# A graph layer on one core: the second sweep's new row formed in one VectorE pass, from a second mixing product on TensorE

## The chip, the core and the metric

The kernel runs on one core of one Trainium2 chip. The metric is the device time of one execution in microseconds (us). The core has TensorE (PE, matrix products into eight PSUM banks), VectorE (DVE), ScalarE (ACT), GpSimd (POOL) and SyncE (SP, which here only issues transfers). Each engine works through its own list of instructions in order; semaphores tie the lists together. Sixteen DMA engines move data between HBM and SBUF.

## The reference, cut to what matters

50,000 nodes have rows x of 256 numbers (C = 256). With xn the row-wise layer norm of x, the layer is

```
agg   = segment_sum(embed[node_type][src] * filter(edges), dst)
gnn   = concat(xn, agg) @ W_comb + b_comb
q     = softmax over each head's 32 channels of (rmsnorm(xn) @ Wq) * scale
mix   = rmsnorm((context^T q) @ w_out + b_out, g_out) + xn
x1    = x + gnn + mix
out   = x1 + ffn(layernorm(x1)) + layernorm(x1)    # ffn only for the half of the rows with the largest weights
```

The context is one 32 x 32 matrix per head, the same for all rows. It is folded with w_out and b_out into one 128 x 256 matrix `g_f`, so that a row's mixing product is o = q_row @ g_f, and the mixing part of x1 is o / rms(o) * g_out. Everything else of x1 (x, the gnn part and xn) is called s_b below, so x1 = o * (1/rms(o)) * g_out + s_b.

## The kernel before

**Sweeps.** 98 blocks of 512 rows are walked three times. The first sweep (to about 870 us) normalises, builds the context and adds edge messages into a table in HBM. The second sweep (about 876 to 1832 us) computes x1 for each block. Then the rows for the feed-forward part are chosen, and the third sweep (from about 2070 us) applies it.

**The second sweep** is written as a software pipeline (`step_b` in each engine's list, `run_steps`): in step s an engine works on several blocks of different ages. Steps 8 to 91 are a hardware loop whose body is four steps, so there is a branch every fourth step. A block has 512 rows as 4 groups (J = 4) of 128 partitions x 256 numbers. Names: `psum[k]` is a PSUM bank (`bank` in the profile), all SBUF scratch is `area`.

What each engine does in step s, in its order:

- SP: loads x, the gather indices and the split normalised rows of block s+3, once `u_ready` says that block s-1 has left the ring of four; stores the output of block s-6.
- POOL: two gathers of block s (indirect DMAs with add, L641, which put the edge sums on top of x), the softmax scaling of block s-1 (L651), the other two gathers of block s.
- PE: the q product of block s-1 (24 matmuls with `wq_s`), the mixing product of block s-3 (4 f32 matmuls with `g_f`), the gnn product of block s-1 (24 matmuls with `wc_s`), 4 transposes of q of block s-2 (L1572). The profile shows an f32 matmul as two records, and all of them through the helper at L1424.
- ACT: log and exp of the variances (L788, L790), copy of the transposed q of block s-3 out of PSUM (L796), exp of block s-1 (L801), squares of x1 of block s-5 (L808), squares of the mixing product of block s-3 straight from PSUM (L816), the layer norm of block s-6 into the output buffer (L826).
- DVE: maximum and subtraction for the softmax of block s-1 (L1115, L1118), s_b of block s-2 (L1127, four passes, with three small Newton steps L1194, L1197, L1200 between), sum and reciprocal of block s-1 (L1137, L1139), then for block s-4 the new row: L1147 multiplies the mixing product in PSUM by 1/rms and by `gout_r` (g_out on every partition) into x1, and L1166 adds s_b to x1 in place and sums the row; then L1206 (`weigh`), the dot product of x1 with the router's weights, and the inputs of the next variances (L1177, L1178).

**PSUM and its waits.** The mixing product of a block stays in PSUM from the product in step s-3 until L1147 one step later, so it has two pairs of banks that blocks take in turn: `MIX = (6, 0)`, banks 6 and 7 or 0 and 1. PE's next product into a pair waits for `mix_used`, which L1147 raises. ACT waits for `mix_ready` before L816.

**Where the x1 step stands.** L1166 waits for `mix_used` of its own block (the same engine's L1147), since it rewrites what L1147 wrote; L1206 waits for `x1_ready`, which L1166 raises. ACT's L808 waits for `x1_ready` as well.

## Time and profile before

| | |
|---|---|
| runs without profile, us | 3112.2, 3113.51 (median), 3114.91 |
| profiled execution, us | 3115.65 |
| its span, us | 3113.9 |
| second sweep, first gather's issue to last, us from the span's start | 880.9 to 1789.8 |
| busy share of the span | PE 81%, DVE 79%, POOL 59%, ACT 50% |
| busy share in the 40 slices of the second sweep's middle | DVE 9 tenths or more, PE 7, POOL 7, DMA 8 to 9 |

Shares of the span mix three sweeps with different limits; only the second sweep is touched by the change, so the rows further down are taken from it. In the profile a busy time is that of the engine's own records; an idle time is put down to what ended it.

### The profile page before, as it was taken

What the parts mean: (1) busy time and instruction counts of PE and PEld (TensorE: products, weight loads), DVE (VectorE), ACT (ScalarE), POOL (GpSimd) and SP (SyncE); (2) the same over time, 40 slices, a digit from 0 to 9 for tenths busy, and PEclk for the clock granted to TensorE, in tenths of its full rate; (3) what the DMA queues carried; (4) which work ended last, traced back from release to release, by engine and by line L of the source; (5) the groups of instructions that cost most, each with busy time, mean ns of one, the idle gap of its engine ahead of it and who ended that gap; (6) DMA issues with size and microseconds to landing.
All of it is one profiled execution on the core that took longest, in us unless ns stands there. A gap on an engine that the chain in (4) does not pass through costs nothing.

```text
span 3113.9 us, 72086 instructions
## 1 busy us (share of the span) xinstructions
PE 2533.6 (81%) x17324; PEld 1857.5 (60%) x17324; DVE 2459.6 (79%) x8413; ACT 1552.3 (50%) x4183; POOL 1828.8 (59%) x1496
## 2 busy tenths in 40 slices
PE   5599999999977777777777722659999999999998
PEld 1366666666656666666666612436666666666666
DVE  7588888888859999999999977646666766766764
ACT  0477677777727777777777740023322322332331
POOL 1366666666567777777777810046565566665563
PEclk7699999999989999999999955579999999999999
DMA  8866656655568989999899840023233232232231
GB/s 262 100 170 171 173 169 169 170 169 169 155 163 217 225 224 220 226 227 219 223 225 224 211 86 0 0 48 78 73 76 76 71 78 76 70 79 75 71 80 46
DMA packets 336447, 433.27 MB, mean 139 GB/s; under 512 B 179629, under 2 KB 257774, under 8 KB 336254
## 3 DMA queue, kind: packets, MB, share of 16 engines
q1 hardware_dynamic: 204382, 290.33, 30.2%
q0 software_dynamic: 106624, 128.86, 22.4%
q10 hardware_dynamic: 25376, 13.31, 2.3%
q8 instruction: 30, 0.49, 0.1%
q14 instruction: 35, 0.29, 0.0%
HBM read 251.42 MB, written 155.23 MB: 131 GB/s over the span
## 4 chain that ended last, share of the span: by engine, by line
PE 41%; DVE 30%; issue 16%; DVEq 4%; DMA 4%; ACT 4%; POOL 0%; ACTq 0%; SPq 0%; POOLq 0%
PE bank L1424 40%; DVE area L1147 4%; DVE area L1166 4%; DVE area L1206 3%; ACT area L755 2%; DVE area L1127 2%; DVE area L1115 2%; DVE area L1137 2%; DVE area L957 2%; DVEq L454 2%; DMA area<-area 2%; DMA slot_tab<-area 1%; DVEq L453 1%; PE bank L1466 1%; DVE area L1269 1%
## 5 line engine op out<-in xcount | busy, mean ns | idle before, releaser
L641 POOL DMA_INDIRECT area<-agg_tab,area x392 | 613.7, 1566 | 116.9 <-issue 104.9
L841 ACT ACTIVATE area<-bank,b_c 128x512 f32<-128x512 f32 x392 | 269.5, 687 | 721.4 <-PE bank L1424 721.4
L1424 PE MATMUL bank<-area,w_s 128*128 128x512 bf16 x2352 | 520.4, 381 | 40.0 <-DMA area<-area 37.5
L1424 PE MATMUL bank<-w_s,area 128*128 128x256 bf16 x4704 | 521.4, 273 | 0.0
L1424 PEld LDWEIGHTS bank<-w_s,area 128*128 128x128 bf16 x4704 | 460.3, 98 | 63.5
L672 POOL DMA_INDIRECT area<-layer_out,area x196 | 206.6, 1054 | 455.6 <-issue 224.6
L1424 PEld LDWEIGHTS bank<-area,w_s 128*128 128x128 bf16 x2352 | 227.8, 98 | 321.7 <-issue 46.5
L1424 PE MATMUL bank<-g_f,area 128*128 128x256 f32 (+1 forms) x784 | 236.1, 454 | 207.4 <-ACT area L796 207.4
L1424 PE MATMUL bank<-area 128*128 128x256 f32 (+5 forms) x1678 | 335.0, 318 | 69.0 <-DVE area L915 26.3
L1424 PEld LDWEIGHTS bank<-area 128*128 128x128 f32 (+3 forms) x1678 | 247.4, 167 | 140.4 <-issue 65.4
L1424 PEld LDWEIGHTS bank<-g_f,area 128*128 128x128 f32 (+1 forms) x784 | 166.8, 224 | 248.0 <-issue 116.4
L1424 PE MATMUL bank<-wc_s,area 128*128 128x256 bf16 (+1 forms) x2352 | 280.5, 277 | 35.0 <-DVE area L1127 35.0
L1424 PEld LDWEIGHTS bank<-wc_s,area 128*128 128x128 bf16 (+1 forms) x2352 | 229.3, 100 | 97.7 <-DVE area L1127 63.3
L608 POOL DMA_INDIRECT agg_tab<-area x98 | 159.3, 1625 | 214.0 <-issue 186.2
L1372 DVE TENSOR_TENSOR area<-area 128x512 bf16<-128x512 f32 x392 | 271.4, 692 | 13.4
L1413 DVE SCALAR_TENSOR_TENSOR area<-bank,area 128x256 f32<-128x256 f32 x196 | 85.8, 480 | 229.1 <-PE bank L1424 227.8
L674 POOL DMA_INDIRECT area<-row_tab,area x196 | 227.1, 1159 | 59.8 <-issue 59.8
L681 POOL DMA_INDIRECT layer_out<-area x196 | 200.9, 1025 | 94.3 <-issue 58.9
L1370 DVE CAST area<-area 128x512 bf16<-128x512 f32 x392 | 168.5, 430 | 106.3 <-ACT area L841 87.9
L826 ACT ACTIVATE area<-area 128x256 f32<-128x256 f32 x392 | 203.5, 594 | 38.1 <-DVE area L1156 37.6
L755 ACT ACTIVATE area<-area 128x256 f32<-128x256 f32 x392 | 203.4, 594 | 17.8 <-DVE area L1033 17.8
L808 ACT ACTIVATE area<-area 128x256 f32<-128x256 f32 x392 | 192.8, 493 | 0.0
(289 smaller groups left out, 4934.5 us busy)
## 6 DMA issues: line engine op xcount, KB each, us to landing
area<-in_x SPq DMA_DIRECT2D x194, 512.0 KB, 3.3
xs_tab<-area SPq DMA_DIRECT2D x98, 512.0 KB, 2.9
area<-xs_tab SPq DMA_DIRECT2D x98, 512.0 KB, 5.8
layer_out<-area SPq DMA_DIRECT2D x97, 512.0 KB, 6.3
agg_tab<-area ACTq DMA_DIRECT2D x1, 12800.0 KB, 60.8
area<-agg_tab,area POOLq DMA_INDIRECT x392
area<-layer_out,area POOLq DMA_INDIRECT x196
area<-row_tab,area POOLq DMA_INDIRECT x196, 3.0
```

What stands on the lines that cost most here:

```text
L608: g.indirect_dma_start(agg_tab, bass.IndirectOffsetOnAxis(ap=goal[:, t.ring(4):t.ring(4) + 1], axis=0), contrib[:, t.ring(4)], None, bound ...
L641: g.indirect_dma_start(x_r[:, k, j], None, agg_tab, bass.IndirectOffsetOnAxis(ap=idx_b[:, k, j:j + 1], axis=0), bounds_check=TABLE - 1, co ...
L672: g.indirect_dma_start(g_r[:, k, j], None, out, bass.IndirectOffsetOnAxis(ap=row_c[:, k, j:j + 1], axis=0), bounds_check=N - 1, oob_is_err ...
L674: g.indirect_dma_start(par[:, k, j], None, row_tab, bass.IndirectOffsetOnAxis(ap=row_c[:, k, j:j + 1], axis=0), bounds_check=N - 1, oob_is ...
L681: g.indirect_dma_start(out, bass.IndirectOffsetOnAxis(ap=row_c[:, k, j:j + 1], axis=0), g_r[:, k, j], None, bounds_check=N - 1, oob_is_err ...
L755: ins = sc.activation(xr[0:n, k4, j], x_r[0:n, k4, j], ACT.Identity, scale=pr[0:n, 7, h + j:h + j + 1], bias=pr[0:n, 9, h + j:h + j + 1])
L808: ins = sc.activation(var_junk[0:n, b.ring(2), j], x1[0:n, b.ring(4), j], ACT.Square, scale=-float(C), bias=x1_sum[0:n, b.ring(4), j:j + 1 ...
L826: ins = sc.activation(o_b[0:n, k, j], x1[0:n, b.ring(4), j], ACT.Identity, scale=mix_r[0:n, b.ring(4), 2, j:j + 1], bias=mix_r[0:n, b.ring ...
L841: sc.activation(h_f[:, m % 4], psum[2 + m % 4][:], ACT.Gelu_apprx_tanh, bias=b1_c[:, m:m + 1]).then_inc(h_act, 1)
L1370: v.tensor_copy(h_s[:, k, 0, m], h_f[:, m % 4]).then_inc(h_hi, 1)
L1372: v.tensor_tensor(h_s[:, k, 1, m], h_f[:, m % 4], h_s[:, k, 0, m], ALU.subtract).then_inc(h_lo, 1)
L1424: return t_.matmul(o, lhs, rhs, start=first, stop=last)
```

## The change

A second 128 x 256 matrix `g_g` = `g_f` * g_out is formed once, after `g_f`. In the second sweep TensorE multiplies q by it as well (call this the fold product), into banks 0 and 1, for block s-4 in step s, just ahead of the mixing product of block s-3. The mixing product with `g_f` now always goes to banks 6 and 7 and serves the sum of squares alone. VectorE's pass over block s-4 reads the fold product, multiplies it by 1/rms and adds s_b, and its accumulator output gives the row sum: the four passes of L1166 go.

The semaphores: `mix_used` is gone. The fold product waits for `qt_ready` of its block and for `x1_ready` of the block before; the mixing product waits for `sumsq_ready` of the block before (ACT's L816); VectorE's pass waits for `fold_ready`; ACT's copy into `q_t` waits for the fold product of two blocks earlier too. PE's list gets one more step at the end.

```diff
+            dve.wait_ge(g_ready, 1)
+            v.tensor_tensor(g_g[:], g_f[:], gout_r[:], ALU.mult)
...
                     wait(act, mix_ready, (b - 1).n)
+                    wait(act, fold_ready, (b - 1).n)
...
-                        ins = sc.activation(sq_junk[0:n, j], psum[MIX[b.ring(2)] + j // 2][0:n, j % 2 * C:(j % 2 + 1) * C], ACT.Square,
+                        ins = sc.activation(sq_junk[0:n, j], psum[6 + j // 2][0:n, j % 2 * C:(j % 2 + 1) * C], ACT.Square,
...
                     wait(dve, o_ready, (b - 3).n)
+                    wait(dve, fold_ready, b.n + 1)
                     for j in range(J):
-                        ins = v.scalar_tensor_tensor(x1[0:n, b.ring(4), j], psum[MIX[b.ring(2)] + j // 2][0:n, j % 2 * C:(j % 2 + 1) * C], powb_out[0:n, (b + 2).ring(4), 0, j:j + 1],
-                                                     gout_r[0:n], ALU.mult, ALU.mult)
-                    ins.then_inc(mix_used, 1)
+                        ins = v.scalar_tensor_tensor(x1[0:n, b.ring(4), j], psum[j // 2][0:n, j % 2 * C:(j % 2 + 1) * C], powb_out[0:n, (b + 2).ring(4), 0, j:j + 1],
+                                                     s_b[0:n, b.ring(4), j], ALU.mult, ALU.add, accum_out=x1_sum[0:n, b.ring(4), j:j + 1])
+                    ins.then_inc(x1_ready, 1)
...
-                    wait(dve, mix_used, b.n + 1, apart=True)
-                    for j in range(J):
-                        row = x1[0:n, b.ring(4), j]
-                        ins = v.tensor_tensor_reduce(row, row, s_b[0:n, b.ring(4), j], 1.0, 0.0, ALU.add, ALU.add, x1_sum[0:n, b.ring(4), j:j + 1])
-                    ins.then_inc(x1_ready, 1)
...
-                b = s - 3
+                b = s - 4
                 if b.within(NB):
                     n = rows_of(b)
                     wait(pe, qt_ready, b.n + 1)
-                    wait(pe, mix_used, (b - 1).n)
+                    wait(pe, x1_ready, b.n)
                     for j in range(J):
-                        o = psum[MIX[b.ring(2)] + j // 2][0:n, j % 2 * C:(j % 2 + 1) * C]
-                        ins = mm(o, q_t[:, b.ring(2), j * P:j * P + n], g_f[:], True, True)
+                        ins = mm(psum[j // 2][0:n, j % 2 * C:(j % 2 + 1) * C], q_t[:, b.ring(2), j * P:j * P + n], g_g[:], True, True)
+                    ins.then_inc(fold_ready, 1)
+                b = s - 3
+                if b.within(NB):
+                    n = rows_of(b)
+                    wait(pe, qt_ready, b.n + 1)
+                    wait(pe, sumsq_ready, b.n)
+                    for j in range(J):
+                        ins = mm(psum[6 + j // 2][0:n, j % 2 * C:(j % 2 + 1) * C], q_t[:, b.ring(2), j * P:j * P + n], g_f[:], True, True)
                     ins.then_inc(mix_ready, 1)
...
-            run_steps(pe, 0, NB + 2, *LOOP_B, step_b)
+            run_steps(pe, 0, NB + 3, *LOOP_B, step_b)
```

TensorE's list inside the second sweep's loop, one step, before (`wq_s`: q product, `g_f`: mixing product, `wc_s`: gnn product, `ident`: transposes):

```order
L1424 MATMUL bank<-wq_s,area 128x128 x23
L1424 MATMUL bank<-g_f,area 128x256 [waits mix_used,qt_ready]
L1424 MATMUL bank<-g_f,area 128x256 x3
L1424 MATMUL bank<-wc_s,area 128x256 [waits u_ready]
L1424 MATMUL bank<-wc_s,area 128x256 x23
```

and after:

```order
L1423 MATMUL bank<-wq_s,area 128x128 x23
L1423 MATMUL bank<-g_g,area 128x256 [waits x1_ready,qt_ready]
L1423 MATMUL bank<-g_g,area 128x256 x3
L1423 MATMUL bank<-g_f,area 128x256 [waits sumsq_ready,qt_ready]
L1423 MATMUL bank<-g_f,area 128x256 x3
L1423 MATMUL bank<-wc_s,area 128x256 [waits u_ready]
L1423 MATMUL bank<-wc_s,area 128x256 x23
```

Four matmuls with `g_g` now stand between the q product and the mixing product, and the mixing product's wait is for ACT's squares where it was for DVE's pass.

VectorE's list in the same loop, from the reciprocal of L1139 (now L1142) to the variances' inputs, before (an `ISA` row of 128x256 is one fused pass with its sum, the `ISA` row of 128x1 reads its accumulator out):

```order
L1139 RECIPROCAL area<-area 128x16 [waits constants_ready,q_sums]
L453 REGISTER_ALU
L1147 SCALAR_TENSOR_TENSOR area<-bank,area,gout_r 128x256 [waits o_ready,constants_ready,newtonb_step]
L1147 SCALAR_TENSOR_TENSOR area<-bank,area,gout_r 128x256 x3
L1155 TENSOR_SCALAR area<-area 128x4 [waits constants_ready,newtonb_step]
L1156 SCALAR_TENSOR_TENSOR area<-area 128x4
L1166 ISA area<-area 128x256 [waits mix_used,constants_ready]
L1166 ISA area 128x1
...
L1206 ISA area<-area,wr_r 128x256 [waits x1_ready,constants_ready]
L1206 ISA area 128x1
...
L1177 TENSOR_SCALAR area<-area 128x4 [waits var_ready,constants_ready,sumsq_ready]
```

and after (L1205 is the old L1206):

```order
L1142 RECIPROCAL area<-area 128x16 [waits constants_ready,q_sums]
L454 REGISTER_ALU
L1151 SCALAR_TENSOR_TENSOR area<-bank,area 128x256 [waits constants_ready,fold_ready,o_ready,newtonb_step]
L1151 SCALAR_TENSOR_TENSOR area<-bank,area 128x256 x3
L1159 TENSOR_SCALAR area<-area 128x4 [waits constants_ready,newtonb_step]
L1160 SCALAR_TENSOR_TENSOR area<-area 128x4
L1205 ISA area<-area,wr_r 128x256 [waits x1_ready,constants_ready]
L1205 ISA area 128x1
...
L1176 TENSOR_SCALAR area<-area 128x4 [waits var_ready,constants_ready,sumsq_ready]
```

The four L1166 passes with their read-outs and their wait are gone; the pass ahead of them has one wait more.

## Rows read from the trace of the kernel before

**Rows 1.** Busy us (records) by engine, PEclk, DMA share, GB/s; middle of second sweep.

```profile
1300.00:1700.00 400.00, 295.74 (x2574) 251.17 (x2572) 381.39 (x1528) 301.32 (x1026) 310.80 (x215) 0.95 0.90 224
```

**Rows 2.** Waits from 1000 to 1700: us in total, times, longest.

```profile
PE bank L1424 <- ACT area L796: 161.8, 74, 2.7
...
POOL area L651 <- DVE area L1139: 76.6, 75, 1.7
...
PE bank L1424 <- DVE area L1127: 20.4, 37, 0.9
```

**Rows 3.** Timeline of DVE: start us, us, what.

```profile
1306.09 0.68 DVE L1115 TENSOR_REDUCE area<-bank 128x16 f32<-128x512 f32 x1
...
1312.06 0.43 DVE L1166 CUSTOM_DVE_ANT_0 area<-area 128x256 f32<-128x256 f32 x1
...
1313.68 0.43 DVE L1206 CUSTOM_DVE_ANT_0 area<-area,wr_r 128x256 f32<-128x256 f32 x1
...
1315.30 0.69 DVE L1115 TENSOR_REDUCE area<-bank 128x16 f32<-128x512 f32 x1
...
1325.23 0.69 DVE L1115 TENSOR_REDUCE area<-bank 128x16 f32<-128x512 f32 x1 [0.40 <-issue]
```

**Rows 4.** One line: all gathers of the second sweep; ns min/median/max, first and last start.

```profile
L641 POOL DMA_INDIRECT area<-agg_tab,area x392: 1542/1559/1827, 880.9 to 1789.8; - x196
```

**Rows 5.** Groups by form from 1000 to 1700: count, busy us, mean ns.

```profile
L1147 DVE SCALAR_TENSOR_TENSOR area<-bank,area,gout_r 128x256 f32<-128x256 f32 x300 | 124.4, 477 | 4.9
...
L1166 DVE DVE_READ_ACCUMULATOR2_ANT area<- 128x1 f32 x300 | 24.8, 83 | 0.0
```

**Rows 6.** Timeline of DVE, threshold search after the sweep: passes with an accumulator output.

```profile
1850.08 0.62 DVE L1269 TENSOR_SCALAR_CACHE_REDUCE area<-area,small_i 128x392 f32<-128x392 f32 x1
1850.62 0.08 DVE L1269 DVE_READ_ACCUMULATOR area<-area,small_i 128x1 f32 x1
```

**Rows 7.** Timeline of PE, early steps, unwaited from q product to mixing product.

```profile
908.75 1.50 PE L1424 MATMUL bank<-wq_s,area 128*128 128x128 bf16 x24
910.09 1.95 PE L1424 MATMUL bank<-g_f,area 128*128 128x256 f32 x8
```

**Rows 8.** Timeline of PE in the middle of the sweep.

```profile
1318.57 2.79 PE L1424 MATMUL bank<-wc_s,area 128*128 128x256 bf16 x24 [0.22 <-DVE area L1127]
1321.20 0.60 PE L1572 MATMUL bank<-ident,area 128*128 128x128 f32 x4
1321.64 1.50 PE L1424 MATMUL bank<-wq_s,area 128*128 128x128 bf16 x24
1325.82 1.97 PE L1424 MATMUL bank<-g_f,area 128*128 128x256 f32 x8 [2.68 <-ACT area L796]
...
1344.78 3.63 PE L1424 MATMUL bank<-g_f,area 128*128 128x256 f32 x8 [2.43 <-ACT area L796]
```

**Rows 9.** Three stretches, columns as in Rows 1: slow clock, busiest DMA.

```profile
1345.00:1347.00 2.00, 2.00 (x5) 1.62 (x6) 2.00 (x9) 1.93 (x7) 1.70 (x2) 0.50 1.08 181
...
1377.00:1379.00 2.00, 2.00 (x26) 1.90 (x24) 2.00 (x11) 1.48 (x6) 1.84 (x2) 1.00 1.25 319
...
1721.00:1758.00 37.00, 28.60 (x247) 24.25 (x246) 36.15 (x148) 28.91 (x100) 29.84 (x21) 0.96 0.94 231
```

**Rows 10.** Timeline of POOL in the middle of the sweep.

```profile
1317.13 1.56 POOL L641 DMA_INDIRECT area<-agg_tab,area  x1 [0.30 <-issue]
1319.55 1.04 POOL L651 TENSOR_TENSOR area<-area 128x512 f32<-128x512 f32 x1 [0.86 <-DVE area L1139]
```

**Rows 11.** Timeline of POOL in the early steps.

```profile
908.07 1.58 POOL L651 TENSOR_TENSOR area<-area 128x512 f32<-128x512 f32 x1
...
915.41 1.55 POOL L641 DMA_INDIRECT area<-agg_tab,area  x1 [0.31 <-issue]
916.47 1.58 POOL L651 TENSOR_TENSOR area<-area 128x512 f32<-128x512 f32 x1
```

**Rows 12.** Timeline of DVE beside Rows 11.

```profile
915.90 2.43 DVE L1166 CUSTOM_DVE_ANT_0 area<-area 128x256 f32<-128x256 f32 x1
```

More of the change, by code:

```diff
@@ L152, in graph_layer @@
         g_f = sb("g_f", [P, C])
+        g_g = sb("g_g", [P, C])
         rms = sb("rms", [P, COLS])
@@ L395, in graph_layer @@
         mix_ready = sem("mix_ready")
+        fold_ready = sem("fold_ready")
         sumsq_ready = sem("sumsq_ready")
@@ L402, in graph_layer @@
         var_ready = sem("var_ready")
-        mix_used = sem("mix_used")
         u_ready = sem("u_ready")
@@ L471, in graph_layer @@
         LAST_B = NB + 5
-        MIX = (6, 0)
         LOOP_C = (4, 4 + (NC - 3 - 4) // 4 * 4)
```

## The prediction, made before the changed kernel ran

> **What bounds the kernel now.** I read the views from coarse to fine. The busy shares by stretch come first: in the middle of the second sweep VectorE is busy 381 of 400 us, TensorE 296, GpSimd 311 [rows 1]. A sum of busy times overlaps pipelined records, so the list of waits comes next: TensorE waits 161.8 us for ACT's copy and 20.4 us for VectorE, GpSimd waits 76.6 us for VectorE's reciprocal [rows 2]; VectorE's own waits are only those at the loop's branch. So VectorE sets the pace and the others wait for it.
>
> The timeline of VectorE gives its step: 9.21 us from one L1115 to the next (1306.09 to 1315.30), and 9.93 in the step with the branch (1315.30 to 1325.23, of which 0.40 is branch and issue) [rows 3]. Three of one and one of the other are 37.56 us for four steps, 9.39 each. As a check, the 392 gathers (98 steps of four) run from 880.9 to 1789.8; less some 7 us from a step's first gather to its last, that is 902 us for 97 steps, 9.30 each, the early steps being shorter [rows 4].
>
> **VectorE's part.** In a step L1166 starts at 1312.06 and L1206 at 1313.68, so the removed passes take 1.62 us [rows 3]. L1206 keeps its wait, now for the pass with the accumulator output. That output was not used by such a pass before. Its read-out is a record of 0.083 us [rows 5]; in the threshold search a 392-element pass with the same output is followed by its read-out and the next pass in the same moment (1850.08, and again 1850.62), so there the read-out pushes nothing [rows 6]. Four of them cost 0 to 0.33 us; below zero is excluded, as the pass reads the same number of elements from PSUM and SBUF as before. I take 0.1, near the rows of the search. VectorE's step: 9.39 - 1.62 + 0.1 = 7.9 us (7.8 to 8.1). The one-off `g_g` costs a pass and a wait before the sweep starts: 0.5 us (one pass 0.48 [rows 5]), on the path.
>
> **TensorE's part.** Unwaited, a step is the sum of the distances between starts: q product to mixing product 1.34 [rows 7], the mixing product itself 1.95 [rows 7], gnn product to transposes 2.63 and transposes to q product 0.44 [rows 8], 6.36 us. The fold product has the form of the mixing product, so it adds at most 1.95, at least some 1.7, since groups overlap by about 0.16 as q product and mixing product do (1.50 against 1.34). TensorE's step becomes 8.1 to 8.3. It stands in the idle time before the mixing product, which is 161.8 / 74 = 2.2 us a step [rows 2]: `qt_ready` of its block is a step old, `x1_ready` was raised in VectorE's previous step. The mixing product's new wait, for ACT's squares of the block before, costs nothing: ACT does those before the copy of `q_t` for which the product waits anyway. Nor does VectorE wait for the fold product: it follows the q product with which VectorE's step begins, ends 2 us later, and is first used 4 us into the step (L1166 starts 5.97 us after L1115 [rows 3], and the four passes of 0.48 [rows 5] stand right before it). Cover gone, the price is a fold product per step, 1.95.
>
> **What is late next: GpSimd.** Its step in the middle has a wait of 0.86 to 1.7 us before L651 [rows 2, 10]. In the early steps it does not wait, and there L651 starts at 908.07 and again at 916.47: 8.40 us a step [rows 11]. The parts agree: in the middle the last gather starts at 1317.13 and L651 at 1319.55, 2.42 later [rows 10], where unwaited it starts 1.06 after (915.41, 916.47) and ends, being 0.54 longer, 0.82 us sooner [rows 10, 11]; 9.21 - 0.82 = 8.39. The change touches nothing of that list. So of the 1.5 us that VectorE gives up, the step can use 0.99.
>
> **The DMA queues.** They are busy 0.90 of 9.39 us [rows 1], 8.45 us of work a step by that measure. It is not a hard end, since packets of several queues overlap: a stretch of 2 us shows 1.25, and the longest busy one, 37 us, 0.94 [rows 9]. Their rings hold four blocks.
>
> **The sum.** Ends for the step: 8.40 (GpSimd alone) and about 8.65. I take 8.5, a little over the floor, since TensorE (8.3) and the queues (8.45) come close behind. Against the profiled execution: 97 x (9.30 - 8.5) = 77.6 us; in the tail after the last gather, where VectorE and ACT take turns, the missing passes give 0 to 6.5 (4 x 1.62), I take 2; minus 0.5 for `g_g`. 79.1 us off 3115.65 (span 3113.9 and 1.75 around it) is 3036.5. The median of the runs lies 2.1 below the profiled execution, so 3034.4. With 8.40 and 5 in the tail it is 3022, with 8.65 it is 3050.
>
> **A rule against the change.** In the early steps one L1166 took 2.43 us, where its fellows take 0.42; it began at 915.90, while GpSimd ran a gather and then L651 until 918.05 [rows 11, 12]. It is the only pass of the sweep that met an L651 for which GpSimd had not waited. By the Trainium skill (SBUF — State Buffer, Who interferes with whom) a VectorE instruction with two SBUF inputs and a GpSimd instruction that reads SBUF exclude each other, and the second to come is blocked until the first is done; this row agrees, with 2.0 us. By that page alone the new pass, with one input in PSUM, is safe, and L1205, with two in SBUF, is not.
>
> **The rivals.**
>
> *TensorE becomes the bound.* For: 8.3 us of work in a list where each product waits for another engine. Also its clock: after a wait of 2.43 us the mixing product took 3.63 us instead of 1.97 [rows 8], with the granted clock at 0.50, the 1.2 GHz level [rows 9]; that happens once in four steps and is 0.4 us a step. Against: with the fold product in it the idle stretch nearly goes. If it stays, 8.3 + 0.4 = 8.7 to 8.8: 97 x 0.55 + 1.5 = 55, 3059 us.
>
> *The queues become the bound.* If they cannot be kept busier than the 0.94 of the longest busy stretch, 8.45 / 0.94 = 8.99: 97 x 0.31 + 1.5 = 32, 3082 us. Against: the short stretches over 1.
>
> *VectorE stays the bound.* If the pass with accumulation takes longer by more than (8.40 - 7.8) / 4 = 0.15 us each. At half its rate it takes some 0.27 more (136 elements more take 0.62 - 0.48 = 0.14 [rows 5, 6], so 256 take 0.27): 7.8 + 1.1 = 8.9, 97 x 0.4 + 1.5 = 40, 3073 us. Against: rows 6.
>
> *The gain goes elsewhere.* Two or three of these together, a step of 9.2 or more: within 0.2% of before.
>
> *Slower: L1205 is blocked in every step.* Now GpSimd waits for VectorE, runs L651 at once and is done in 1.04 us, before the two-input passes begin. If GpSimd is the later one, L651 comes unwaited as in rows 11, and L1205 may meet it: 7.9 + 2.0 = 9.9 us, 97 x 0.6 = 58 slower, less 1.5: 3170 us. It decides from a stall of 1.4 us a step. Against: a VectorE held up that long is no longer ahead, GpSimd waits for it again and the meeting ends; the stall should settle at what VectorE has to spare, 0.5 us, which costs nothing.
>
> **Chances.** Forecast (GpSimd's pace, 3022 to 3050) 0.50; TensorE 0.17; queues 0.10; VectorE 0.08; gain gone 0.05; slower 0.10. The range reaches from 3022 to 3085 and leaves out the last two and what is below the floor. A measurement of this kernel can tell 0.2%, 6 us, from no change: faster by more 0.85, within it 0.05, slower by more 0.10.
>
> **What would show it.** Right: no four passes between the new pass and L1205; VectorE's step with idle time of about half a microsecond before L1115 or L1127 (waiting for TensorE or a gather); GpSimd's waits for the reciprocal near zero, L651 at 1.5 us or more, gathers from 881 to about 1713; TensorE's wait for ACT down from 2.2 us to under 0.5 and its granted clock at 1.00. Wrong: GpSimd still waiting while VectorE is full (rival three); gather durations or landings that grow, with VectorE waiting for them (rival two); L1205 records over 1 us in many steps (the last); TensorE without gaps and VectorE waiting for it (rival one). A third sweep that changes would be outside all of this.

## The result and the profile after

The changed kernel takes 3037.16 us (median of 4 runs, 3034.26 to 3039.24) beside 3112.86 us of the kernel before (4 runs, 3110.08 to 3114.91): a ratio of 0.976, 95% interval 0.974 to 0.977, or 76 us less. The forecast was 3034. The profiled execution takes 3037.05 us, span 3035.3; the one before took 3115.65 and 3113.9, so 78.6 us have to be found in the traces.

They are found with two rows of a kernel: the gathers of the second sweep (L641, both kernels) and the first operation of the threshold search, whose wait for the last store is the same before and after. Four rows: gathers of after (those of before are [rows 4]), gathers of the third sweep, and the search's first operation of before and of after.

```profile
L641 POOL DMA_INDIRECT area<-agg_tab,area x392: 1543/1564/1827, 881.3 to 1715.8; - x196
L672 POOL DMA_INDIRECT area<-layer_out,area x196: 995/1002/1281, 1948.3 to 2967.2; - x196
```

```profile
1832.15 0.57 DVE L1223 TENSOR_SCALAR area<-stat,wr_sum 128x392 f32<-128x392 f32 x1 [5.12 <-DMA layer_out<-area]
```

```profile
1751.27 0.57 DVE L1222 TENSOR_SCALAR area<-stat,wr_sum 128x392 f32<-128x392 f32 x1 [5.12 <-DMA layer_out<-area]
```

| stretch | before, us | after, us | difference | prediction's term |
|---|---|---|---|---|
| start of the second sweep's gathers | 880.9 | 881.3 | -0.4 | -0.5 |
| first gather to last | 908.9 | 834.5 | 74.4 | 77.6 |
| last gather to the search | 42.4 | 35.5 | 6.9 | 2 |
| search to the end of the span | 1281.7 | 1284.0 | -2.3 | none |

So a step went from 9.30 us to (834.5 - 7) / 97 = 8.53; the forecast was 8.5. The last row of the table is no larger than the scatter of the runs and is left unexplained.

The 6.9 us of the tail have two parts, which the first VectorE operation of the last block's step tells apart (84 partitions; before, then after):

```profile
1791.33 0.68 DVE L1115 TENSOR_REDUCE area<-bank 84x16 f32<-84x512 f32 x1
```

```profile
1715.12 0.68 DVE L1118 TENSOR_REDUCE area<-bank 84x16 f32<-84x512 f32 x1
```

Before, it comes 1.5 us behind the last gather (1789.8), after, 0.7 us ahead of it (1715.8): 2.2 us, since VectorE no longer lags behind the gathers. From there to the search it is 40.8 us before and 36.2 after: the other 4.7 us, over the four blocks still to be done.

The busy times by stretch, in the columns of [rows 1] and for the same 400 us:

```profile
1300.00:1700.00 400.00, 381.69 (x3189) 328.31 (x3187) 382.46 (x1490) 324.84 (x1122) 349.77 (x235) 1.00 0.99 246
```

TensorE rises from 296 to 382 us, which is the fold product and 10% more steps, less what the lower granted clock (0.95 before, 1.00 now) had cost; VectorE, which lost four passes a step, is as busy as before (382 for 381). The DMA share is 0.99. Read alone, this line would name VectorE again. The list of waits, 1000 to 1700, says more:

```profile
POOL area L641 <- issue: 75.4, 286, 0.3
PEld bank L1423 <- ACT area L797: 47.5, 64, 1.0
...
PE bank L1423 <- ACT area L797: 20.9, 44, 0.6
...
DVE area L1151 <- issue: 10.3, 58, 0.2
```

TensorE's wait for ACT is down from 161.8 us in 74 times [rows 2] to 20.9 in 44. The line of GpSimd waiting for the reciprocal before L651 is gone: GpSimd, which had 76.6 us of waits there, has none. It is the engine that sets the pace. Its timeline over one step:

```profile
1309.02 1.55 POOL L641 DMA_INDIRECT area<-agg_tab,area  x1 [0.30 <-DVE area L1142]
1310.08 1.58 POOL L651 TENSOR_TENSOR area<-area 128x512 f32<-128x512 f32 x1
1311.82 1.71 POOL L641 DMA_INDIRECT area<-agg_tab,area  x1 [0.16 <-issue]
1313.83 1.58 POOL L641 DMA_INDIRECT area<-agg_tab,area  x1 [0.30 <-issue]
1315.72 1.55 POOL L641 DMA_INDIRECT area<-agg_tab,area  x1 [0.30 <-issue]
1317.58 1.55 POOL L641 DMA_INDIRECT area<-agg_tab,area  x1 [0.30 <-DVE area L1142]
```

From 1309.02 to 1317.58 is 8.56 us, with nothing between the records but 0.16 and 0.30 us of issue. (In two rows the view puts the 0.30 down to the reciprocal, L1142; it is the same 0.30 as where it is put down to issue, so nothing is waited for there.) The gather behind L651 takes 1.71, its fellows 1.55 to 1.58. VectorE beside it shows why VectorE looks full:

```profile
1310.13 0.48 DVE L1151 SCALAR_TENSOR_TENSOR area<-bank,area 128x256 f32<-128x256 f32 x1
...
1310.53 1.16 DVE L1159 TENSOR_SCALAR area<-area 128x4 f32<-128x4 f32 x1
...
1311.68 0.41 DVE L1205 CUSTOM_DVE_ANT_0 area<-area,wr_r 128x256 f32<-128x256 f32 x1
...
1328.67 0.17 DVE L1159 TENSOR_SCALAR area<-area 128x4 f32<-128x4 f32 x1
```

L1159 works on 4 numbers a partition. It takes 0.17 us in the step with the branch (1328.67) and 1.16 in this one, where it ends as L651 ends (1310.08 + 1.58 = 1311.66). It is counted as busy, yet it stands still. And L1205 starts at 1311.68, 0.14 us ahead of the gather of 1311.82. Both meetings are taken up by the experiments.

### The profile page after: what moved, and what is told of

Same layout as the page of the kernel before. It is cut to its first block, busy times and chain, and to the rows that moved or that the text cites. A ratio compares the mean times of both kernels' runs of the same rounds, so it can differ in the third digit from the quotient of the medians.

```text
span 3035.3 us, 73449 instructions
## 1 busy us (share of the span) xinstructions
PE 2652.1 (87%) x18108; PEld 1967.2 (65%) x18108; DVE 2381.8 (78%) x8022; ACT 1541.9 (51%) x4183; POOL 1844.2 (61%) x1496
## 4 chain that ended last, share of the span: by engine, by line
PE 38%; DVE 26%; issue 19%; ACT 8%; DMA 5%; DVEq 4%; POOL 0%; ACTq 0%; SPq 0%; POOLq 0%
PE bank L1423 37%; DVE area L1151 4%; ACT area L827 3%; DVE area L1130 3%; ACT area L755 2%; DMA area<-area 2%; DVE area L1140 2%; DVE area L958 2%; DVEq L455 2%; DVE area L1205 1%; DMA slot_tab<-area 1%; DVEq L454 1%; PE bank L1465 1%; DVE area L1369 1%; DVE area L1118 1%
## 5 line engine op out<-in xcount | busy, mean ns | idle before, releaser
L641 POOL DMA_INDIRECT area<-agg_tab,area x392 | 625.2, 1595 | 117.5 <-issue 91.2
L1423 PE MATMUL bank<-g_f,area 128*128 128x256 f32 (+1 forms) x784 | 193.3, 389 | 27.5 <-ACT area L797 26.2
L1423 PE MATMUL bank<-g_g,area 128*128 128x256 f32 (+1 forms) x784 | 190.6, 386 | 1.1 <-DVE area L1151 1.1
```

Source lines behind the costliest of these rows:

```text
L641: g.indirect_dma_start(x_r[:, k, j], None, agg_tab, bass.IndirectOffsetOnAxis(ap=idx_b[:, k, j:j + 1], axis=0), bounds_check=TABLE - 1, co ...
L1423: return t_.matmul(o, lhs, rhs, start=first, stop=last)
```

## The experiments

Each was built from the kernel before or the changed one; the times of the kernel before were taken beside each group of runs (3113.5 us for the first four, 3109.5 for the next four, 3108.8 for the last three), so ratios are compared, and rows within a trace. Step here is the mean distance between the gathers behind L651 from 1000 to 1600, unless the first and last gather are given. By this measure the changed kernel's step is 8.55; 8.53 is the mean over the whole sweep, with its early steps.

### The fold product alone

The new product and its banks, with both old passes of VectorE, starting from the kernel before. (L1147's pass multiplies the folded product by g_out once more, so x1 is another number.)

```diff
+                    wait(dve, fold_ready, b.n + 1)
                     for j in range(J):
-                        ins = v.scalar_tensor_tensor(..., psum[MIX[b.ring(2)] + j // 2]..., gout_r[0:n], ALU.mult, ALU.mult)
+                        ins = v.scalar_tensor_tensor(..., psum[j // 2]..., gout_r[0:n], ALU.mult, ALU.mult)
...
+                        ins = mm(psum[j // 2]..., q_t[...], g_g[:], True, True)
+                    ins.then_inc(fold_ready, 1)
```

> TensorE's half of the change alone: the fold product is there, but VectorE keeps its two passes (first the product by 1/rms and g_out, then s_b added with the row sum), both from the fold product's banks. g_out is thus multiplied in twice, which changes the output's mixing part. Theory 1 (the fold product lies in TensorE's idle time): VectorE sets the pace as before, 9.4 us a step, 3110 to 3120 us. Rival (the product costs time itself, by TensorE's queue or its clock): a share of 1.95 us a step, 3150 us or more.

Measured: 3118.49 us, ratio 1.0017 [1.0008, 1.0027]; the step is 9.46 (9.40 in the kernel before). Window and waits from 1300 to 1600:

```profile
1300.00:1600.00 300.00, 268.42 (x2168) 222.22 (x2168) 282.77 (x1137) 225.66 (x763) 233.54 (x160) 1.00 0.89 223
```

```profile
POOL area L652 <- DVE area L1143: 32.5, 32, 1.8
PE bank L1429 <- ACT area L798: 22.6, 31, 0.9
...
DVE area L1152 <- issue: 4.3, 24, 0.2
```

TensorE is busy 268 of 300 us and still waits 0.7 us a step: the product lies in what had been idle time. It costs 5 us all the same. VectorE's pass now has an idle time of 0.18 us ahead of it (24 in 300 us), its additional wait, in three steps of four; part of that gap was there before, and the part about the prediction sizes it at 0.10 us a step. The step itself is 0.06 longer, 97 x 0.06 = 6. The time is the one expected (3110 to 3120).

### The new pass alone

The one pass reads the old mixing product, no second product, starting from the kernel before. (g_out is left out. TensorE's mixing product waits for `x1_ready` where it waited for `mix_used`.)

```diff
-                                                     gout_r[0:n], ALU.mult, ALU.mult)
-                    ins.then_inc(mix_used, 1)
+                                                     s_b[0:n, b.ring(4), j], ALU.mult, ALU.add, accum_out=x1_sum[0:n, b.ring(4), j:j + 1])
+                    ins.then_inc(x1_ready, 1)
...
-                        ins = v.tensor_tensor_reduce(row, row, s_b[0:n, b.ring(4), j], 1.0, 0.0, ALU.add, ALU.add, x1_sum[...])
```

> VectorE's half alone, on the kernel before: one pass that multiplies the mixing product by 1/rms, adds s_b and sums the row, no second pass, and no fold product. g_out is left out of the output. Theory 1 (GpSimd's list is the bound, 8.40 us a step, stretched to 8.53 where VectorE's two-input passes hold up a gather): 3037 us as with the whole change, within 5. Rival (what lies between 8.40 and 8.53 is TensorE's fold product): 8.40 us a step, 3024 us.

Measured: 3077.28 us, ratio 0.9882 [0.9866, 0.9899], 40 us above both expectations. The second sweep is that of the changed kernel within 0.02 us a step (8.53), as theory 1 has it, but the third sweep is 40 us longer:

```profile
L640 POOL DMA_INDIRECT area<-agg_tab,area x392: 1543/1564/1800, 879.9 to 1713.2; - x196
L671 POOL DMA_INDIRECT area<-layer_out,area x196: 995/1002/1281, 1949.2 to 3008.1; - x196
```

The gathers of the third sweep take 1058.9 us from first to last, 1018.9 in the changed kernel and 1019.1 in the kernel before, whose code of that sweep is the same. The timeline of TensorE there shows one stop in each body of the loop (nine of them over 2.5 us, where the changed kernel and the kernel before have none in the loop), here the one of 2257:

```profile
2257.24 5.08 PE L1418 MATMUL bank<-area,w_s 128*128 128x512 bf16 x15 [3.15 <-DMA area<-area]
```

and the DMA queues from 1990 to 2910 show what goes with it (queue, kind: packets, MB, share):

```profile
q14 instruction: 49, 0.40, 0.2%
```

The changed kernel and the kernel before have 6 such packets in 920 us of that sweep. The profile puts the stop down to a transfer into `area`; that it is the instruction packets is read from their number alone. The granted clock then falls for a while: 0.57 on the mean from 2258 to 2262, that is mostly its lower level, 1.2 GHz, after the 3.15 us in which TensorE stood. A later run takes this up.

### The changed kernel without the softmax scaling

L651 works on one number a partition instead of 512. (The softmax is left unscaled.)

```diff
-                    g.tensor_tensor(qv, qv, q_inv[0:n, k].unsqueeze(2).to_broadcast([n, 16, DH]), ALU.mult).then_inc(q_scaled, 1)
+                    g.tensor_tensor(q_e[0:n, k, 0:1], q_e[0:n, k, 0:1], q_inv[0:n, k, 0:1], ALU.mult).then_inc(q_scaled, 1)
```

> The changed kernel with GpSimd's softmax scaling (L651, 128x512) left out except for one column, so the mixing part is computed from unscaled values. GpSimd's list then needs some 7.5 us a step. Theory 1 (GpSimd is the bound): the next one sets the pace, TensorE with 8.3 us, 3012 to 3020 us. Rival (the DMA queues are the bound, with 8.45 us of work at a share of 0.99): no change beyond 5 us, 3032 to 3037. Rival (VectorE is the bound, with its stalls): the stalls go with L651, and TensorE's 8.3 is the end too; told from theory 1 by the stalls' sum only.

Measured: 2989.35 us, ratio 0.9601 [0.9585, 0.9617]: 48 us below the changed kernel, with all its work on VectorE, TensorE and ACT, and 23 us below the lowest that I expected, since TensorE's 8.3 was too high. Window, and the timeline of TensorE over a step:

```profile
1300.00:1600.00 300.00, 295.25 (x2527) 261.24 (x2528) 284.14 (x1178) 260.46 (x895) 241.20 (x187) 1.00 1.03 259
```

```profile
1319.07 1.50 PE L1422 MATMUL bank<-wq_s,area 128*128 128x128 bf16 x24
1320.41 1.95 PE L1422 MATMUL bank<-g_g,area 128*128 128x256 f32 x8
1322.19 1.89 PE L1422 MATMUL bank<-g_f,area 128*128 128x256 f32 x8
1323.92 2.78 PE L1422 MATMUL bank<-wc_s,area 128*128 128x256 bf16 x24
...
1326.97 1.22 PE L1422 MATMUL bank<-wq_s,area 128*128 128x128 bf16 x19
```

So it was not the queues and not TensorE that held the changed kernel. This run alone doesn't part GpSimd from a VectorE with its stalls, as they go with L651; the run without the weighing does. The gathers now run from 880.3 to 1666.1, a step of 8.03. TensorE goes round in 7.90 us (1319.07 to 1326.97) when it waits for nothing. The queues are no bound either at 8.5: their share here is 1.03 at 259 GB/s, where the changed kernel shows 0.99 at 246.

### The new pass alone, without the scaling

The two edits before it together.

> e2 and e3 together: no fold product, one pass on VectorE, and GpSimd's scaling left out but for one column (g_out and the scaling are missing from the output). TensorE needs 6.4 us a step, GpSimd 7.5, VectorE 7.9. Theory 1: VectorE sets the pace, 7.95 us, 97 x 0.58 = 56 us under the changed kernel, 2980 us. Rival (the DMA queues end near a share of 1): 8.4 us or more, 3024 to 3035 us.

Measured: 3024.64 us, ratio 0.9713 [0.9697, 0.973], with the long third sweep again (40 us more, nine stops). Read alone, this time is that of the rival; without the 40 us it is near theory 1, and the step decides. The gathers of the second run from 878.6 to 1660.6, a step of 7.99, 0.04 less than with the product:

```profile
1300.00:1600.00 300.00, 241.84 (x2244) 207.35 (x2242) 282.64 (x1186) 259.70 (x895) 248.53 (x187) 1.00 1.03 261
```

TensorE has 58 us to spare here and the step hardly moves. VectorE is not quite full either: from 1300 to 1600 it waits 6.9 us, in 29 times, for the q product, 0.18 a step, so its own work is 7.8 us a step, or 7.9 with the wait for the fold product that this kernel lacks. Below GpSimd's floor, TensorE (7.90) and VectorE stand side by side. That the queues (1.03 in both runs) would allow less than 8.0 is not shown.

### The changed kernel without the weighing of the row

L1205's four products with wr are replaced by a copy of the sums.

```diff
-                for j in range(J):
-                    ins = v.tensor_tensor_reduce(dot_junk[0:n, j], x1[0:n, b.ring(4), j], wr_r[0:n], ...)
-                return ins
+                return v.tensor_copy(x1_dot[0:n, b.ring(4)], x1_sum[0:n, b.ring(4)])
```

> Leaves out the weighing of the new row: the four products with wr (L1205 of the changed kernel) are replaced by one small copy of the row sums, so the mixing weights are not the right ones; all else is the changed kernel. Theory A (GpSimd sets the step, and the gather behind L651 is stretched from 1.57 to 1.71 us because L1205 begins just ahead of it): the four gathers and L651 are then 1.57 + 1.58 + 1.55 + 1.55 + 1.58 and their gaps, a step of 8.40 instead of 8.53, 97 x 0.13 = 13 us less: 3021 to 3026 us, and the gather behind L651 takes 1.57 us in the trace. Theory B (VectorE still sets the step): four passes of 0.40 us go, the step falls to TensorE's 8.1 or so, 3000 to 3010. Theory C (the queues set it): nothing on VectorE matters, 3033 to 3040.

Measured: 3022.24 us, ratio 0.9718 [0.9703, 0.9733]; step 8.41. Theory A, in the size and in the row: the gather behind L651 takes 1.57 us. It also settles that VectorE with its stalls was not the bound: it lost four passes, and the step moved by 0.14 only. L1159 is still held (0.91 on the mean), and beside that VectorE now has 0.85 us a step of idle time (waits from 1300 to 1600), where in the changed kernel it had none in that place:

```profile
1310.06 1.57 POOL L641 DMA_INDIRECT area<-agg_tab,area  x1 [0.16 <-issue]
```

```profile
L1159 DVE TENSOR_SCALAR area<-area 128x4 f32<-128x4 f32 x36 | 32.8, 911 | 0.0
```

```profile
DVE area L1118 <- PE bank L1421: 30.7, 36, 1.0
```

### The small operations between the third and the fourth pass

Same work as the changed kernel; L1159, L1160 and the copy behind them go up by one pass.

```diff
-                    for j in range(J):
-                        ins = v.scalar_tensor_tensor(x1[0:n, b.ring(4), j], ...)
-                    ins.then_inc(x1_ready, 1)
+                    for j in range(3):
+                        new_row(b, j)
                 b = s - 6
                 ...
+                b = s - 4
+                if b.within(NB):
+                    for j in range(3, J):
+                        ins = new_row(b, j)
+                    ins.then_inc(x1_ready, 1)
```

> The changed kernel with the same work; on VectorE the two small operations for the layer's factors (L1159, L1160) and the copy behind them stand between the third and the fourth pass over the new row instead of behind the fourth, so that when L651 ends and lets the small one go, a pass that reads PSUM comes next, and no L1205 begins just ahead of the gather. Theory A: the gather behind L651 is 1.57 us again, the step 8.40 to 8.45, so 3024 to 3030 us: faster than the changed kernel by 0.2 to 0.4%. Rival: L1205 is not what stretches it (any operation of VectorE does, or L651's own end), the step stays 8.53 and the time 3033 to 3040. Second rival: x1_ready comes later by the small operations' 0.3 us and the step is longer, above 3040.

Measured: 3021.42 us, ratio 0.9717 [0.9704, 0.973], step 8.43: faster than the changed kernel, and 2.6 us below what was expected at the least. GpSimd's timeline:

```profile
1309.32 1.59 POOL L651 TENSOR_TENSOR area<-area 128x512 f32<-128x512 f32 x1
1311.07 1.57 POOL L641 DMA_INDIRECT area<-agg_tab,area  x1 [0.17 <-issue]
...
1318.34 1.04 POOL L651 TENSOR_TENSOR area<-area 128x512 f32<-128x512 f32 x1
```

In one step of four (18 of 71) L651 takes 1.04 us, the duration it has behind a wait: there it starts 1.66 us after the gather before it (1316.68) instead of 1.06. So VectorE comes last again in that step and costs it some 0.06, which is part of why the step is 8.43 and not 8.41.

### The small operations ahead of the four passes

Same work again; L1159 and L1160 stand ahead of the passes.

```diff
                 b = s - 6
                 if b.within(NB):
+                    ...
+                    v.tensor_scalar(mr[:, 2], rr, 1.0, None, ALU.add)
+                    v.scalar_tensor_tensor(mr[:, 3], ...).then_inc(factors_ready, 1)
                 b = s - 4
                     ...
                     ins.then_inc(x1_ready, 1)
-                b = s - 6
-                    ...
```

> The changed kernel with the same work; on VectorE the small operations for the layer's factors (L1159, L1160) stand ahead of the four passes over the new row. Theory A (whichever SBUF-to-SBUF operation of VectorE meets L651 is held until L651 ends): the small ones take 0.16 us, the first L1205 of three steps in four is held instead and recorded at 0.9 to 1.4 us, the gather behind L651 is still stretched (1.65 to 1.8), time 3033 to 3042. Rival (only the small operation is held, L1205 isn't): L1205 stays at 0.40 to 0.48, VectorE gains up to 0.6 us a step and starts L1205 well ahead of the gather; the step goes to 8.40 and the time to 3022 to 3028.

Measured: 3021.81 us, ratio 0.9718 [0.9703, 0.9733], step 8.43. My theory was half right. The stall did move on to L1205:

```profile
1309.79 1.10 DVE L1205 CUSTOM_DVE_ANT_0 area<-area,wr_r 128x256 f32<-128x256 f32 x1
```

```profile
1310.77 1.57 POOL L641 DMA_INDIRECT area<-agg_tab,area  x1 [0.17 <-issue]
```

but the gather, which starts 0.17 us behind the end of L651 (1309.01 + 1.59), takes 1.57, so the time is not the 3033 to 3042 of my theory but, within 0.2 us, the rival's. That an L1205 runs when the gather starts is not enough to stretch it.

### When a gather is stretched

The traces of all the kernels answer that together (but for the one without the weighing, which has no such pass). From 1000 to 1600, 748 gathers start at most 0.37 us behind an L1205 (or L1166) that was not itself held by L651. Grouped by that age, whatever the kernel and whichever of the four gathers:

```
age of the pass, us   gathers   mean us of the gather
0.00 to 0.03             61      1.570
0.04                     17      1.675  (1.57 to 1.84)
0.05 to 0.07             73      1.798
0.08 to 0.10             55      1.778
0.11 to 0.14            169      1.719
0.15 to 0.17             53      1.711
0.18 to 0.22             77      1.661
0.23 to 0.25             11      1.625
0.26 to 0.28             48      1.600
0.29 to 0.31             48      1.574
0.32 to 0.37            136      1.573
```

The other 2872 gathers of all thirteen traces in that stretch, those beside a held pass among them, take 1.56 on the mean and none over 1.60. From 0.05 on, the excess over 1.57 is 0.29 us less the age: the gather is held until some 0.29 us after the pass began, about 0.7 of the pass's record of 0.41, and then runs as usual. One that starts first, or up to 0.03 us behind the pass, isn't held, and the passes that follow don't hold it again. In the changed kernel the gather behind L651 starts 0.05 to 0.15 us behind L1205 in 55 of 70 steps, which costs it 0.14 to 0.26, 0.14 a step on the mean. In the kernel before, the passes of L1166 and L1206 were 0.29 us or older when a gather met them in this stretch. In its early steps, though, the same meeting stood in the trace. Here is the gather, and then the pass, which began 0.04 us before it:

```profile
926.60 1.81 POOL L641 DMA_INDIRECT area<-agg_tab,area  x1 [0.16 <-issue]
```

```profile
926.56 0.42 DVE L1166 CUSTOM_DVE_ANT_0 area<-area 128x256 f32<-128x256 f32 x1
```

What the two share was not tested; the table shows the timing alone.

### The fold product twice

Each product with g_g is issued a second time; the result is the same.

```diff
                     for j in range(J):
+                        mm(psum[j // 2]..., q_t[...], g_g[:], True, True)
                         ins = mm(psum[j // 2]..., q_t[...], g_g[:], True, True)
```

> The changed kernel with each of the four g_g products issued twice (the second is the same again; output unchanged). Prices the product where it has no cover. If TensorE's work in a step is 7.9 to 8.0 us and four more products take 1.7 to 1.8 us, its step becomes 9.7 above GpSimd's 8.53: 97 x (9.7 - 8.53) = 113 us more, 3145 to 3155. If TensorE was already at 8.3, as the prediction had it, 10.0: 3180. If something else sets the step and TensorE still has room, below 3100.

Measured: 3138.82 us, ratio 1.0094 [1.0078, 1.0109], 105 us above the changed kernel by the two ratios. TensorE is busy 300 of 300 us:

```profile
1310.03 1.50 PE L1423 MATMUL bank<-wq_s,area 128*128 128x128 bf16 x24
1311.37 3.67 PE L1423 MATMUL bank<-g_g,area 128*128 128x256 f32 x16
...
1319.66 1.50 PE L1423 MATMUL bank<-wq_s,area 128*128 128x128 bf16 x24
```

```profile
POOL area L651 <- DVE area L1142: 35.4, 31, 1.4
```

Its step is 9.63 us (1310.03 to 1319.66), 7.90 and a second product of 1.73. GpSimd waits for the reciprocal again, as in [rows 2]. That is the price of the product without cover. It lies below my 3145 to 3155: the step is 9.63 where I had put 9.7, the early steps are shorter (the gathers take 932.6 us, 9.54 a step), and the kernel before is 3 us faster on this chip.

### The pass alone, in a longer program

The second kernel once more, with 145 one-column memsets of a scratch buffer in VectorE's program ahead of the second sweep.

```diff
+            for i in range(145):
+                v.memset(dot_junk[:, 0, i:i + 1], 1.0)
             v.memset(varsum, 1.0)
```

> The kernel with the new pass alone, made longer: 145 one-column memsets of a scratch buffer are added to VectorE's program ahead of the second sweep, so that this program is about as long as in the kernel before (1619 against 1474 entries). TensorE's list is left as it was, entry for entry that of the kernel before. In the pass-alone kernels TensorE stood still for 3.2 us once in a body of the third sweep's loop, with 49 packets of the instruction queue in that sweep where the others have 6. Theory: it is a matter of where the programs lie, not of what they do; then the longer one should have the third sweep of the kernel before (1019 us from its first gather to its last instead of 1059), 6 such packets, and with 145 x 0.06 = 9 us more ahead of the sweep come to 3037 to 3050 us. Rival: something in the data or the timing of the shortened second sweep does it; the third sweep stays at 1059 and the time at 3077 to 3090.

Measured: 3028.28 us, ratio 0.9744 [0.9729, 0.9759]. That is 9 us below the lowest that I expected: the memsets run from 870.9 to 875.1, 4.2 us together, and the sweep's first gather starts no later for them (875.2; 879.9 without). But longer by 145 operations, the kernel is by the ratios 43 us faster than without them. The third sweep:

```profile
L671 POOL DMA_INDIRECT area<-layer_out,area x196: 995/1002/1281, 1944.2 to 2958.7; - x196
```

```profile
q14 instruction: 7, 0.06, 0.0%
```

1014.5 us, 7 instruction packets. The 40 us had nothing to do with what the pass computes: they went when VectorE's list was made longer, with TensorE's own list unchanged. It is no simple rule of length: the kernel without the weighing, whose VectorE list is shorter still beside a longer one of TensorE, has 6 packets. With the 40 us out of the way the pass alone comes within 0.1% of the changed kernel (0.9744 and 0.9753 on one chip; 3 us, inside the intervals), so no price of the product itself is to be seen.

### The changed kernel and the reordered one side by side

The changed kernel as it is, and the one with the small operations between the third and the fourth pass, on one chip.

> The changed kernel as it is, beside the next one on the same chip, since two chips differ by some 3 us here. Expected as before: 0.976 of the kernel before, the gather behind L651 at 1.71 us, a step of 8.53.

> The kernel with the small operations between the third and the fourth pass over the new row, once more, directly beside the changed kernel. If the step is 8.41 against 8.53, 97 x 0.12 = 12 us less than the changed kernel of the same call (10 to 14). If its 3021 us came from the chip and not from the order of the operations, less than 5.

Measured: 3030.74 us (3030.11 to 3034.92, 5 runs; ratio 0.9753 [0.974, 0.9767]) and 3020.61 us (3019.74 to 3021.77, 5 runs; ratio 0.9715 [0.9702, 0.9729]). The order of a few small operations is worth 10.1 us, at the lower end of the 10 to 14 forecast; first to last gather is 834.4 and 823.0 us, 11.4 apart.

```profile
L641 POOL DMA_INDIRECT area<-agg_tab,area x392: 1543/1564/1823, 875.5 to 1709.9; - x196
```

```profile
L641 POOL DMA_INDIRECT area<-agg_tab,area x392: 1542/1559/1617, 877.0 to 1700.0; - x196
```

## Where the prediction held and where not

**The bound moved from VectorE to GpSimd.** Right, and shown: without the scaling on GpSimd the same kernel takes 48 us less; without the weighing on VectorE the step moves by 0.14 only; no wait before L651 is left, and L651 is 1.58 us in all 70 steps from 1000 to 1600, the form it has when it comes unwaited. The first gather's row and the last's (881 to 1716) stand 3 us from the forecast 1713.

**The step, 8.5.** The mechanism was right, the size 0.03 off, 3 us of the sweep's term. The reason I gave for lying above the floor, TensorE and the queues close behind, was wrong. The floor of 8.40 is real (8.41 without L1205, 8.43 reordered), and what lies above it in the changed kernel is the one gather a step that L1205 holds, 0.14 us. No step of the prediction had that. Its rule against the change spoke of VectorE's passes meeting L651, not a gather, and the longest gather of [rows 4], 1.83 us against a median of 1.56, was not looked into.

**TensorE 8.1 to 8.3.** Too high: 7.90. The sum was meant to be one of distances between starts, but took the mixing product's record, 1.95, for its distance. The fold product follows the q product and precedes the mixing product without a break, so its distance is what counts, 1.73 to 1.78 us and not 1.95, and that of the mixing product became 1.73 too. So the "TensorE becomes the bound" rival was 0.4 us further off than I made it; its clock term was gone as forecast (granted clock 1.00).

**VectorE 7.9, within 7.8 to 8.1.** Right as far as the runs tell: 7.8 of its own in a step of 7.99, in the pass-alone run without the scaling, and 7.9 with the fold product's wait. The read-outs are cheap: passes with the accumulator output start 0.407 us apart (from 1308.91 to 1310.13 in three), in the kernel before, without it, 0.393: four records of 0.48 take 1.66 us there, in the timeline row below. Four of them cost 0.05 us and not 0.1.

```profile
1309.92 0.25 DVE L1139 RECIPROCAL area<-area 128x16 f32<-128x16 f32 x1
1310.26 1.66 DVE L1147 SCALAR_TENSOR_TENSOR area<-bank,area,gout_r 128x256 f32<-128x256 f32 x4
```

What I missed is the wait for the fold product: I called it free, since the product is long done. It is, and still the pass starts later behind the reciprocal:

```profile
1308.48 0.25 DVE L1142 RECIPROCAL area<-area 128x16 f32<-128x16 f32 x1
1308.91 0.48 DVE L1151 SCALAR_TENSOR_TENSOR area<-bank,area 128x256 f32<-128x256 f32 x1 [0.17 <-issue]
```

From 1000 to 1600 the distance between these two starts is 0.32 us on the mean in the kernel before and in the two pass-alone kernels, and 0.42 in the changed kernel, with the fold product alone and without the scaling: 0.10 us a step, wherever the wait for `fold_ready` stands. While GpSimd sets the pace that is hidden; in the run with the product alone 5 us came out.

**The queues.** 0.94 was no end: 0.99 in the changed kernel and 1.03 at a step of 8.03. The longest busy stretch of the kernel before was its demand, not the limit of the queues.

**The tail, 2 in 0 to 6.5.** It gave 6.9. The term that the prediction had, the missing passes, gave 4.7, inside its range. The other 2.2 it put at nothing: VectorE was still behind the gathers when they ended, and is no longer. With 6.9 for 2 it is the largest error of a single term, and its sign cancels that of the step.

**L1205 blocked, the rival on the slow side.** Its mechanism came about, its price did not. An SBUF operation of VectorE is held by L651 in three steps of four (63 of 82), but it is L1159, first in line behind the passes, which I had not thought of; held ones last up to 1.49 us there (1.52 in the whole sweep), and the mean from 1000 to 1700 is 0.82 against 0.16:

```profile
L1159 DVE TENSOR_SCALAR area<-area 128x4 f32<-128x4 f32 x82 | 67.0, 816 | 0.0
```

The stall takes what VectorE has to spare, as the argument against that rival said (there 0.5, here 0.65). I had looked for VectorE's spare time as idle time before L1118 or L1130. It is not there, it is inside the record of L1159. The rule I quoted from the Trainium skill (SBUF — State Buffer, Who interferes with whom) names operations with two SBUF inputs, and L1205 held for 1.10 us in the run with the small operations ahead agrees with it. L1159 has one input. That it may be held too stands in the same section of the Trainium skill, for operations that can use both ports, and by the Trainium skill (VectorE: DVE Perf Modes, Mode 2×_2P — use both read ports for one tensor) an f32 tensor_scalar from SBUF is one; the 1.16 us against 0.17 agree with that. I had read the rule for the large passes only. The row for which the prediction says that it agrees with the rule fits it in part: by the records L1166 began at 915.90 and L651 at 916.47 [rows 11, 12], so the one held was the first to come, not the second. L1159 (1310.53 behind 1310.08) and the L1205 of 1309.79 (behind 1309.01) were the second.

**The result 3 us from the forecast** is luck in part: two errors of opposite sign, 3 us in the sweep and 5 in the tail, beside 2 us that no step accounts for. The bound and the size of the step are what held.

## What to carry to other kernels

When the bound engine is relieved, read the next engine's step where it runs unwaited, here the early steps, and take that as the floor. The busy shares of the middle hide it: an operation on 4 numbers that is recorded at 1 us is one that stands still, and an engine full of such records has time to spare. Then look at which operations of VectorE meet the new bound's SBUF operations, small ones too, and at what starts just before them: moving three small operations by one pass gave 10 us that cost nothing. When an experiment changes a stretch that it doesn't touch, compare that stretch's rows, the instruction packets among them, before reading its total: 40 us of one run here had nothing to do with the edit's work and went when a list was made longer.

## What the runs showed of the hardware

- A gather issued by GpSimd is held by a running VectorE pass with two SBUF inputs until some 0.29 us after the pass's start (128 x 256 f32, record 0.41), once, and only if the pass began 0.04 us or more ahead of it and was not itself held by GpSimd's operation; 0.27 us at most on a gather of 1.57. This is from 748 such meetings.
- A VectorE operation of 4 numbers a partition was held for up to 1.36 us (1.52 for 0.16) by a GpSimd operation of 1.58.
- The same TensorE list ran a loop of the third sweep with 49 instruction packets beside a VectorE list of 1474 entries and with 7 beside one of 1619: a stop of 3.2 us in each body and 40 us in all. Why was not looked into.
- Where VectorE's list has one more wait, long satisfied, the pass behind it starts 0.10 us later in the mean step.
- The DMA share of a stretch of 300 us can be 1.03, at 259 GB/s.
